# One DMA for each copy of 16 rows in a stack, in place of DMAs for runs of 3, 2 and 1 copies

### What is the reference?

```python
q = (x_norm @ W_q + b_q).reshape(B, N, 16, 16)
k = (ctx_or_x @ W_k + b_k).reshape(B, S, 16, 16)
scores = einsum('bqhd,bkhd->bhqk', q, k) * 16 ** -0.5
out = softmax(scores) @ v        # one attention keeps only the top 16 scores of a query
```

### What does the change do?

All loads of stacks from DRAM are issued copy by copy, and the counts that the semaphores are waited for rise from three to six a stack. A query copy has its 16 rows as the outermost dimension on both sides. The bytes, the order of the stacks and everything else stay as they were.

```diff
@@ -945,7 +945,7 @@
 
         def loads(a):
 
-            return len(K_RUNS) + has_mask(a)
+            return PAIRS + has_mask(a)
 
         def handed_on(a, p):
 
@@ -953,7 +953,7 @@
 
         def half_loads(a, p):
 
-            return 16 * sum(PAIRS if handed_on(a, h) else len(Q_RUNS) for h in range(p % 4, p + 1, 4))
+            return 16 * sum(PAIRS for h in range(p % 4, p + 1, 4))
 
         def q_loads(s, slot):
 
@@ -993,7 +993,7 @@
 
         def wait_second_keys(pe, s, p):
 
-            pe.wait_ge(k_second_loaded[unit(ATTENTION[s], p)], (before(s, of_tokens) + 1) * 16 * len(K_RUNS))
+            pe.wait_ge(k_second_loaded[unit(ATTENTION[s], p)], (before(s, of_tokens) + 1) * 16 * PAIRS)
 
         class sp_loads:
 
@@ -1017,9 +1017,10 @@
                         src = q_parts[u // 2, p // UNITS, part:part + 1, rows, :]
                     else:
                         src = q_own[u // 2, part:part + 1, rows, :]
-                    src = src.rearrange("x (d j) t -> x d (j t)", j=HG)
-                    sp.dma_start(q_view(a, p)[at * HD:(at + n) * HD, :, :], src.to_broadcast([n, HD, HG * a[3]]))\
-                        .then_inc(q_loaded[p % 4], 16)
+                    src = src.rearrange("x (d j) t -> d (x j t)", j=HG)
+                    for pair in range(at, at + n):
+                        dst = q_view(a, p)[pair * HD:(pair + 1) * HD, :, :].rearrange("p j t -> p (j t)")
+                        sp.dma_start(dst, src).then_inc(q_loaded[p % 4], 16)
 
             def hand_on(self, item):
 
@@ -1048,11 +1049,13 @@
                 a, sp = self.a, self.sp
                 rows = slice(u % 2 * 64, u % 2 * 64 + 64)
                 for at, n in K_RUNS:
-                    if of_tokens(a):
-                        src, dst = k_parts[u // 2, chunk, 0:n, rows, :], k_view(a, u)[at * HD:(at + n) * HD, chunk, :, :]
-                    else:
-                        src, dst = kc_parts[a[1] * KT + u // 2, 0:n, rows, :], k_view(a, u)[at * HD:(at + n) * HD, :, :]
-                    sp.dma_start(dst, src.rearrange("x (d j) t -> x d (j t)", j=HG)).then_inc((k_second_loaded if chunk else k_loaded)[u], 16)
+                    for part in range(n):
+                        pair = slice((at + part) * HD, (at + part + 1) * HD)
+                        if of_tokens(a):
+                            src, dst = k_parts[u // 2, chunk, part, rows, :], k_view(a, u)[pair, chunk, :, :]
+                        else:
+                            src, dst = kc_parts[a[1] * KT + u // 2, part, rows, :], k_view(a, u)[pair, :, :]
+                        sp.dma_start(dst, src.rearrange("(d j) t -> d (j t)", j=HG)).then_inc((k_second_loaded if chunk else k_loaded)[u], 16)
 
             def context_keys(self, units):
 
```

### What does the profiler show before the change?

How to read it: one execution, slowest core, us unless ns; L and a number is a source line. 1 busy time by engine, 2 the same in 40 slices (tenths; PEclk the granted TensorE clock), 3 DMA queues, 4 the chain that set the end, 5 groups by cost and what they waited for, 6 DMA issues and landing times.

```text
span 1241.0 us, 16568 instructions; the slowest of 8 cores (1210.1 to 1241.0 us)
## 1 busy us (share of the span) xinstructions
PE 971.5 (78%) x5536; PEld 473.7 (38%) x5536; DVE 658.6 (53%) x1916; ACT 527.6 (43%) x926; POOL 259.9 (21%) x324
## 2 busy tenths in 40 slices
PE   4859879999846699923387999999998588569567
PEld 2522222332412256612364444544555235124325
DVE  6858758884443331522238698894224555455221
ACT  2415546667513441411245577782112355126332
POOL 4400541600100320300203332462001011001020
PEclk9878979999957899955668597998999689679757
DMA  7422413000134200232502111000001210331110
GB/s 223 143 74 67 100 37 74 14 1 2 42 78 128 57 1 0 67 120 74 165 13 81 51 52 40 2 2 1 1 0 49 93 52 26 98 96 61 30 39 9
DMA packets 44395, 70.16 MB, mean 57 GB/s; under 512 B 11662, under 2 KB 32790, under 8 KB 43542
## 3 DMA queue, kind: packets, MB, share of 16 engines
q1 hardware_dynamic: 43078, 68.80, 18.5%
q10 hardware_dynamic: 1232, 0.30, 0.1%
HBM read 52.46 MB, written 14.62 MB: 54 GB/s over the span
## 4 chain that ended last, share of the span: by engine, by line
PE 49%; DMA 17%; DVE 12%; SPq 10%; issue 7%; ACT 4%; POOL 1%; ACTq 0%; DVEq 0%; POOLq 0%
PE ps L737 7%; PE ps L719 7%; DMA work<-work 6%; PE ps L1288 5%; PE ps L1365 5%; DMA work<-q_parts 5%; PE ps L1323 4%; SPq L1055 4%; SPq L1021 3%; PE ps L1615 2%; PE ps L1616 2%; PE ps L749 2%; PE ps L1404 2%; PE ps L1537 2%; DMA work<-q_own 1%
## 5 line engine op out<-in xcount | busy, mean ns | idle before, releaser
L1705 ACT ACTIVATE work<-ps 128x1024 f32<-128x1024 f32 (+1 forms) x232 | 222.0, 982 | 283.5 <-PE ps L1337 86.3
L1841 DVE TENSOR_REDUCE work<-ps 128x1 f32<-128x512 f32 x320 | 212.9, 689 | 92.2 <-PE ps L1288 90.2
L1288 PE MATMUL ps<-work 96*128 96x512 bf16 x320 | 136.7, 433 | 38.2 <-DMA work<-q_own 14.2
L643 POOL TENSOR_TENSOR work<-work,minus_half 128x2 f32<-128x2 f32 (+1 forms) x36 | 27.1, 754 | 425.7 <-DVE work L855 425.7
L1844 DVE TENSOR_REDUCE work<-ps 128x2 f32<-128x308 f32 x144 | 62.5, 475 | 96.2 <-PE ps L1293 94.2
L737 PE MATMUL ps<-work,weights 128*128 128x512 f32 (+1 forms) x224 | 92.4, 573 | 2.7 <-ACT work L778 2.7
L1323 PE MATMUL ps<-work 98*128 98x512 bf16 x256 | 81.1, 399 | 12.8 <-DMA work<-work 11.3
L1293 PE MATMUL ps<-work 96*128 96x154 bf16 (+1 forms) x288 | 47.0, 286 | 51.0 <-DMA work<-q_parts 33.6
L1288 PEld LDWEIGHTS ps<-work 96*128 96x128 bf16 x320 | 31.5, 100 | 139.0 <-DVE work L1841 81.5
L1365 PE MATMUL ps<-work,v_ones 128*32 128x256 f32 (+1 forms) x960 | 82.5, 418 | 0.6 <-ACT work L1705 0.6
L1254 POOL TENSOR_TENSOR work<-work 128x308 f32<-128x308 f32 x64 | 53.6, 837 | 100.2 <-ACT work L1758 81.7
(11 more groups left out here) (136 smaller groups left out, 1660.3 us busy)
## 6 DMA issues: line engine op xcount, KB each, us to landing
q_parts<-work SPq DMA_DIRECT2D x20, 384.0 KB, 3.5
work<-q_parts SPq DMA_DIRECT2D x37, 192.0 KB
work<-q_parts SPq DMA_DIRECT2D x37, 128.0 KB
k_parts<-work SPq DMA_DIRECT2D x12, 384.0 KB, 4.9
work<-k_parts SPq DMA_DIRECT2D x24, 192.0 KB
work<-k_parts SPq DMA_DIRECT2D x24, 128.0 KB
work<-q_parts SPq DMA_DIRECT2D x37, 64.0 KB
weights<-in_L_xcond_w_ada SPq DMA_DIRECT2D x1, 2304.0 KB, 9.1
```

The costliest lines, as they stand in the source:

```text
L1288: last = nc.tensor.matmul(dst, qs[0:R_PAIRS, j, t * P:(t + 1) * P], k_cols(a, u, R_PAIRS, j, kh * CW, CW), start=True, stop=True)
L1705: nc.scalar.activation(dst, src, ACT.Exp, scale=SCALE).then_inc(exp_done, 1)
L1841: ins_ = nc.vector.tensor_reduce(rows_max[:, j, t, kh:kh + 1], src, AX.X, ALU.max)
```

### What were the times without the change?

| what | value |
|---|---|
| time, median of 3 (range) | 1234.05 us (1232.43 to 1238.59) |
| span of the profiled execution, slowest core | 1241.0 us |
| spans of the 8 cores | 1210.1 to 1241.0 us |
| busy: TensorE matmul, VectorE, ScalarE, GpSimd | 78%, 53%, 43%, 21% |
| SyncE's DMA queue, share of 16 DMA engines | 18.5% |
| DMA over the span | 70.16 MB, mean 57 GB/s |
| chain that ended last, by engine | TensorE 49%, DMA 17%, VectorE 12%, SyncE's queue 10%, issue 7% |
| loads from `q_parts` | 111 DMAs, issue 403/699/6881 ns (min/median/max) |
| loads from `q_own` | 21 DMAs, 416/700/3180 ns |
| loads from `k_parts` | 72 DMAs, 406/720/2998 ns |
| loads from `kc_parts` | 48 DMAs, 343/607/733 ns |

### Did it help?

The kernel now needs 7.3% less time.

The changed kernel took 1149.66 us (median; 1142.89 to 1198.29) against 1236.32 us of the kernel before on the same chip: ratio 0.9271, 95% interval 0.9199 to 0.9343. (The highest time had one die at a lower granted clock; ratios here leave such executions out.) The profiled execution took 1156.37 us, its span on the slowest core was 1154.6 us, against 1241.0 us.

The account below looks back on a forecast made before the run. TensorE was taken to wait for stacks held by slow, poorly spread transfers. Savings of 18, 8, 8, 12, 8 and 9 us made 63, less a quarter 47, giving 1187 us, range 1155 to 1215.

Parts of the forecast that it names:

- Main cause: Stack loads on SyncE's queue: runs of 3, 2 or 1 copies dealt to few of 16 DMA engines, 5.67 us a stack.
- The step that failed: Queue cost of a big stack copy by copy: about 3.9 us in place of 5.7, from copies issued in 0.645 us each.
- The window stage: Ten stack loads from 542.76 us shrink by some 10 us, the last landing by 8: 18 us.
- The first self stage: First self-attention's 15.82 us wait becomes about 8, with 9 more issues ahead: 8 us saved.
- The wait of the last self-attention: Last self-attention: its 14.37 us wait gives about 8 us.
- The row transfers of the first cross and the window attention: Small transfers queued behind stacks, 11.61 and 8.90 us, fall to about 4: some 12 us, perhaps 8 for others.
- 9 us of query waits: Starts of the cross stages: query waits give 3 us net each, some 9.
- The quarter taken off: Whole kernel: a quarter of 63 us goes to waits ending just after and a lower granted clock, leaving 47 us.
- The rival: Stage starts: if spread was not the limit, doubled issuing adds 1.9 us to some 20 stacks, about 1265 us; slower 0.06.

### Why was the forecast right in direction and too small?

**Main cause, forecast and shown.** The loads of stacks were slow because a DMA for a run of 3 or 2 copies was spread over three or two of the 16 DMA engines: its outermost dimension had 3 or 2 entries. Four key stacks in a row kept SyncE's queue for 22.68 us, with 3.5 engines busy at 73 GB/s; with each copy a DMA of 16 rows outermost they took 11.07 us, with 10.7 engines busy at 141 GB/s, and the kernel fell from 1236.32 to 1149.66 us. That it is the spread and not the number of DMAs was shown by a kernel with the same six DMAs a stack, each with its 16 rows in two groups and the group outermost: 1327.57 us, 7.76 us a stack. With eight groups in place of two, and nothing else changed, a stack took 4.16 us and the kernel 0.957 of the time before. The small packets count the engines: 84 stacks x (6 x 16 - (3 + 2 + 16)) = 6300, the rise from 11662 to 17962. The Trainium skill, "DMA: Bandwidth & Descriptors", section "Why a DMA increments its semaphore by 16 and not by 1", says that the slowest dimension above size 1 on both sides sets the number of engines, as the largest divisor of both up to 16. By that rule the three runs get 3, 2 and 16 engines, and the packet counts of this case agree with it.

**The step that failed: the issue was priced from the wrong row.** The forecast gave a stack 3.9 us of the queue, six times 0.645 us, from the on-chip copies that stand for the first query stack of a cross attention. That transfer has the same 64 KB, but 64 rows on one side and 16 on the other. The new loads have 16 on both; an issue took 418 ns, a stack 2.77 us. The trace of before had a transfer of that very form, the run of one copy. In the first self stage's second stack of keys it was issued in 0.42 us, behind 0.70 and 0.62 us for the runs of three and two:

```profile
L1055 SPq DMA_DIRECT2D work<-k_parts x1: 417/417/417, 56.3 to 56.3; - x1
```

The kernel with eight groups, at 4.16 us a stack, is about what the forecast had in mind, and it took 1173.84 to 1189.46 us, around the forecast 1187. The changed kernel lies below that by 0.957 - 0.927, or 3.0% of the time before: 37 us, give or take some 15. How much of these 37 us is the issue and how much the step from 8 to 16 engines wasn't separated. But with 5.0 of 8 engines busy the queue was mostly issuing, and in the last cross stretch (between the first projection matmuls of two stages, median of the 8 cores), where the DMA engines were 13% busy on the profiled core, the eight-group kernel took 58.4 us against 51.0.

**The window stage was sized at 18 us up to its late query load, and gave 35.** On the profiled cores the first key load stood 81.2 us ahead of the landing that TensorE waited for (520.73 to 601.93), and 46.2 us after (494.74 to 540.96). The forecast counted ten stacks from 542.76 us on, and put 10 us on them, where its own price of 3.9 us gives 12. All ten shrank by 18.2 us (50.9 to 32.7), as an issue costs less than was put; of that, 15.6 lie ahead of the load waited for (44.7 to 29.1). Its landing fell from 14.52 to 3.58 us, 10.9 where 8 had been put. And the stretch ahead of the ten stacks was left out: four stacks and the stores of the parts stood in the same backlog. The second pairs of stores, of queries and of keys, took 4.63 and 6.29 us to issue before, and 0.95 and 1.48 after; this stretch went from 22.0 to 13.6 us, the last 8.4 of the 35.

**The first self stage: 8 us forecast, 9.4 saved, with two misses in it.** The wait of 15.82 us for the first queries was to fall to about 8, and it left the chain altogether: on the profiled cores the work behind it stood 12.7 us earlier (a row transfer of 8 KB on ScalarE's queue was issued at 106.73 us in place of 119.40). But the row transfers that TensorE waits for there did not fall to about 4 us. They cost 5.58 and 13.82 us in the chain of before, and one of 19.96 us after, issued 2.1 us behind 2.8 MB of weight loads on SyncE's queue; on the eight cores it was 11.8 to 21.2 us. In the kernel with eight groups that row was issued 9 us ahead of the weights on the profiled core, and on five cores there was no such wait over 3 us. Its start and first self-attention took 296.9 us, less than the 302.1 of the changed kernel, for all its dearer issues. That the weights held the row up is read from this order and wasn't tested by itself. That 8 and 9.4 lie so close is in part luck.

**The other stages.** The wait of the last self-attention was put at 8 us and its stretch saved 16.9, again with stacks of 2.7 in place of 3.9 us. The row transfers of the first cross and the window attention were put at about 4 us each from 11.61 and 8.90. The window's took 4.88, and the cross attention's left the longest pieces of the chain. The cross stretches, put at 9 us of query waits and the row transfer, together saved 31.6 us (16.9, 12.8 and 1.9). With the queries alone issued copy by copy the first of them already took 100.7 us, with the keys alone 113.7, so it is the loads of queries that paid there.

**The quarter taken off was too much.** The forecast took 16 of 63 us back for waits that end just after and for a lower clock. Such a wait was met in the first self stage, as told above. But the stretches of all stages (median of the 8 cores) sum to 94.9 us saved. The mean granted clock rose, from 0.828 to 0.846 on the 8 cores to 0.855 to 0.890. Most of that is arithmetic: on the profiled core, 86 us at 0.56, between the 0.54 and 0.58 of the window stage, taken out of 1241.0 us at 0.829 leaves 0.849, and 0.855 was measured.

Only the stretch with the top-16 attention came out longer, 206.6 against 202.3 us, and that goes with the clock granted there. Four cores with 0.76 or 0.77 took 210.5 to 210.8 us, two with 0.81 took 202.2 and 202.7, and one with 0.88 took 191.5; TensorE was busy 193 to 194, 184 and 172 us for the same matmuls. Before, one core had 0.76 and took 210.6 us. In the four kernels that put back or altered one part of the change the medians were 200.6 to 202.5 us. Whether the change makes the lower clock more frequent, one profiled execution can't tell.

**The rival.** If the spread over the engines were not the limit, doubled issuing was to cost 1.9 us a stack at some 20 starts, which the forecast added up to about 1265 us; 20 x 1.9 gives 1272. The spread was the limit, so it didn't come out. The cost that it names is real where stacks are short: an issue of 643 ns made the last cross stretch longer than before, 58.4 against 53.0 us, with issues of stack loads 32% of its chain on the profiled core. At 418 ns a short stack costs 2.7 in place of 1.8 us of the queue, and the same stretch took 51.0 us, against 49.5 with either the queries or the keys alone issued copy by copy.

### What carries over to other kernels?

Look at the DMA share beside the GB/s in the stage where an engine waits for loads. Here 25% busy, with issues of 1 to 3 us each, meant transfers spread over a few engines, and a broadcast or a part index as outermost dimension had done that. Put a dimension of 16 outermost on both sides, if need be by more DMAs. Price the added issues from a row of exactly the new form, dimensions included, and count everything that stands in the same backlog, stores and small transfers of other queues too. Then look at what the earlier loads now run into: here a small transfer was issued just behind large weight loads, and TensorE waited some 20 us for it.

### What did the runs show of the hardware that was not expected?

An issue on SyncE's queue took 643 ns with three dimensions in the access pattern (eight groups of 2 rows) and 418 ns with two (16 rows), for the same 64 KB. Contexts' stacks of 20 KB a copy had 643 and 417 ns, so it isn't the size. With two groups of 8 rows, three dimensions as well, they had 588 ns. So both the third dimension and the number of groups seem to count; the two weren't varied apart.

The same 68.8 MB on SyncE's queue kept the 16 DMA engines busy for 15.9% of the span with two groups outermost, 18.5% before, 20.4% with eight groups and 22.7% with sixteen, of spans of 1321.8, 1241.0, 1182.7 and 1154.6 us: 210, 230, 241 and 262 us of all 16 engines. Four key stacks show it more sharply: 0.13 of 16 engines at 53 GB/s, or 25 GB/s for a busy engine, against 0.67 at 141 GB/s, or 13 GB/s. When more engines work at once, each moves less in its busy time. What they share and contend for was not measured.
